# State-space layer: the residual summed by an identity product and copied by ScalarE, and half of the input projection put ahead of a sum over states

## The edit

The product of the identity and the residual becomes the first product into bank 7, so that this bank then holds the new residual. VectorE's sum (`add_resid`) goes; ScalarE copies the bank to the residual in chunk 1 of the next group, after the decays for chunk 2 and ahead of the SiLUs; VectorE keeps the statistics, in chunk 2 as before. After the last group ScalarE copies too. The second half of the input projection moves, in chunk 6, from behind `reduce(g, 5)` to ahead of it.

```diff
@@ -53,7 +53,7 @@
 PAIRED = (0, 1, 2, 3, 7)
 AT_SILU, AT_RANK, AT_RANK_OUT, AT_DT, AT_SOFTPLUS, AT_STEPS = 1, 2, 3, 3, 4, 5
 
-AT_GATE, AT_OUT, AT_RESID = 1, 1, 2
+AT_GATE, AT_OUT, AT_ANSWER, AT_STATS = 1, 1, 1, 2
 
 AT_NORMALISE, AT_TURN, AT_COPY, AT_IN, AT_PAD, AT_CONV = 0, 4, 5, 5, 6, 7
 OPENING = 1
@@ -833,6 +833,11 @@
                     act.activation(decay_ps(n)[:, :, 1:], delta[par].rearrange("p k (b s) -> p (k b) s", b=GB)[:, :, 1:],
                                    ACT.Exp, scale=a_neg[:, 2 * c + n:2 * c + n + 1]).then_inc(decay_ready, 1)
 
+            def answer(g):
+                act.wait_ge(ssm_ps, g + 1)
+                act.activation(resid[:, bass.ds(GB * g, GB), :], ps[0:S, 7, :].rearrange("p (b d) -> p b d", b=GB),
+                               ACT.Copy).then_inc(resid3_ready, 1)
+
             def step(g, par, more=True, before=True, turn_next=True):
                 for c in range(CHUNKS):
                     if more:
@@ -848,6 +853,8 @@
                         decays(g, c + 1, par)
                     elif more:
                         decays(g + 1, 0, 1 - par)
+                    if before and c == AT_ANSWER:
+                        answer(g - 1)
                     if not before and c == OPENING:
                         pad(1)
                     if more and c == AT_SILU:
@@ -887,6 +894,7 @@
             step(GROUPS - 3, 1)
             step(GROUPS - 2, 0, turn_next=False)
             step(GROUPS - 1, 1, more=False, turn_next=False)
+            answer(GROUPS - 1)
 
         @block.scalar
         def _(act):
@@ -1373,10 +1381,7 @@
                 dve.wait_ge(res_ready, KT * g + KT)
                 dve.tensor_tensor(yT, ps[:, 6, 0:KT * N].rearrange("p (k s) -> p k s", k=KT), silu_res[par], ALU.mult).then_inc(yT_ready, 1)
 
-            def add_resid(g):
-                dve.wait_ge(ssm_ps, g + 1)
-                r = resid[:, bass.ds(GB * g, GB), :]
-                dve.tensor_tensor(r, ps[0:S, 7, :].rearrange("p (b d) -> p b d", b=GB), r, ALU.add).then_inc(resid3_ready, 1)
+            def statistics(g):
                 dve.wait_ge(resid3_ready, g + 1)
                 for q in range(GB):
                     dve.bn_stats(stats[:, GB * g + q, :], resid[:, GB * g + q, :]).then_inc(stats_done, 1)
@@ -1387,8 +1392,8 @@
                     if before and c == AT_GATE:
                         gate(g - 1, 1 - par)
                     scans(g, c)
-                    if before and c == AT_RESID:
-                        add_resid(g - 1)
+                    if before and c == AT_STATS:
+                        statistics(g - 1)
                     if more and not turn_next and c == AT_EARLY:
                         dve.wait_ge(stats_done, 3 * B + EARLY_SEQS.stop)
                         dve_layernorm(dve, 5, EARLY_SEQS)
@@ -1418,7 +1423,7 @@
             step(GROUPS - 2, 0, turn_next=False)
             step(GROUPS - 1, 1, more=False, turn_next=False)
             gate(GROUPS - 1, 1)
-            add_resid(GROUPS - 1)
+            statistics(GROUPS - 1)
 
         @block.vector
         def _(dve):
@@ -1888,8 +1893,10 @@
 
             def skip(g, par, r):
                 if r == 0:
+                    pe.matmul(ps[0:S, 7, 0:GB * D].rearrange("p (b d) -> p b d", b=GB), ident[0:S, 0:S],
+                              resid[:, bass.ds(GB * g, GB), :], start=True, stop=False, skip_group_check=True)
                     pe.matmul(ps[0:S, 7, 0:GB * D].rearrange("p (b d) -> p b d", b=GB), ones2[:, 0:S],
-                              outskip_b.unsqueeze(1).broadcast_to([2, GB, D]), start=True, stop=False, skip_group_check=True)
+                              outskip_b.unsqueeze(1).broadcast_to([2, GB, D]), start=False, stop=False, skip_group_check=True)
                 for k in range(KT):
                     pe.matmul(ps[0:S, 7, r * D:(r + 1) * D], x3T[par][:, k, r * S:(r + 1) * S], skip_w[:, k, :], start=False,
                               stop=False, skip_group_check=True)
@@ -1922,6 +1929,8 @@
                         skip(g, par, 1)
                     if turn_next and c == AT_TURN:
                         turn(g + 2)
+                    if turn_next and c == AT_IN + 1:
+                        project_in(g + 2, par, 1)
                     if c > 0:
                         reduce(g, c - 1, par)
                     if more and c == AT_RANK:
@@ -1933,8 +1942,8 @@
                             pe.wait_ge(resid3_ready, g)
                         skip(g, par, 0)
                     if turn_next:
-                        if AT_IN <= c < AT_IN + 2:
-                            project_in(g + 2, par, c - AT_IN)
+                        if c == AT_IN:
+                            project_in(g + 2, par, 0)
                         if c == AT_CONV:
                             convolve(g + 2, (0,))
                     if not more:
```

## The program it belongs to

```python
# x = layernorm(h), 16 sequences of 113 rows, width 256; 16 states
x_in, res = split(x @ in_proj_w.T + in_proj_b)
xc = silu(causal_depthwise_conv(x_in, 4 taps) + conv_b)
delta, Bp, Cp = split(xc @ x_proj_w.T + x_proj_b)
delta = softplus(delta @ dt_proj_w.T + dt_proj_b)
ys = scan over rows of  s = exp(delta * A) * s + delta * Bp * xc
y = ((ys * Cp).sum(states) + xc * D_param) * silu(res)
h = h + y @ out_proj_w.T + out_proj_b + (x @ skip_proj_w.T + skip_proj_b)
```

## Baseline

| what | value |
|---|---|
| time, median of 3 (lowest to highest) | 747.88 us (744.7 to 751.26) |
| the profiled execution, its span | 745.19 us, 743.2 us |
| busy over the span: PE, DVE, ACT, POOL | 89%, 68%, 50%, 40% |
| 470 to 640 us: ACT's decays (L833) waited for DVE's scans | 44.3 us, 50 times |
| 470 to 640 us: DVE's drives (L1358) waited for PE's spread (L1867) | 3.4 us, 5 times |
| 470 to 640 us: PE's sums (L1885) waited for POOL's products (L531) | 10.6 us, 12 times |
| 470 to 640 us: ACT's two table loads of a group (L791, L799) | 1283 ns each |
| 470 to 640 us: DVE's statistics (L1382) x6 | 418 ns each |
| one group: DVE's gates (L1374) at its two ends, start | 490.81 and 519.05 us |
| the same group: DVE's statistics (L1382), start | 497.36 us |

### Profiler output for the unedited kernel

One profiled execution on the slowest core, in us unless ns is written; L12 is line 12 of the kernel. 1 busy time (PEld: TensorE's weight loads), 2 busy tenths in 40 slices (PEclk: granted clock), 3 DMA queues, 4 the chain that ended last, 5 costly groups with the idle time before them and its releaser, 6 DMA issues. The chain is left out here.

```text
span 743.2 us, 12680 instructions
## 1 busy us (share of the span) xinstructions
PE 662.8 (89%) x4153; PEld 482.3 (65%) x4153; DVE 508.4 (68%) x1319; ACT 370.8 (50%) x839; POOL 295.4 (40%) x249
## 2 busy tenths in 40 slices
PE   7799999998999998999996689899899985888785
PEld 5578888886566698999994556566566562444343
DVE  0678888887551225444215779999999999975986
ACT  0366676775311112222212666866866864724774
POOL 0011111110016103211211059889888886850526
PEclk9999999999999999999998899999999998998999
DMA  9900000000316137678624202202202202000003
GB/s 255 348 9 1 0 0 0 0 1 26 104 52 215 31 89 283 209 237 273 219 105 115 100 2 101 100 2 101 100 0 101 100 1 100 1 0 1 0 2 99
DMA packets 21007, 64.80 MB, mean 87 GB/s; under 512 B 4287, under 2 KB 12643, under 8 KB 16995
## 3 DMA queue, kind: packets, MB, share of 16 engines
q1 hardware_dynamic: 18851, 58.48, 23.3%
q0 software_dynamic: 2112, 5.77, 2.5%
HBM read 57.53 MB, written 6.70 MB: 86 GB/s over the span
## 5 line engine op out<-in xcount | busy, mean ns | idle before, releaser
L1368 DVE TENSOR_TENSOR_SCAN arena<-ps,arena 128x452 f32<-128x452 f32 x128 | 133.7, 1087 | 7.0 <-ACT ps L833 2.2
L531 POOL TENSOR_TENSOR arena<-arena 128x904 f32<-128x904 f32 x64 | 124.5, 1946 | 32.9 <-DVE arena L1368 28.6
L833 ACT ACTIVATE ps<-arena,sh_w 128x448 f32<-128x448 f32 x128 | 78.9, 631 | 57.5 <-DVE arena L1368 57.2
L1694 PE MATMUL ps<-work,arena 128*128 128x128 f32 x704 | 82.7, 276 | 2.5 <-DMA arena<-in_ex_w 2.5
L606 ACT ACTIVATE work<-ps,work 113x113 f32<-113x113 f32 x256 | 68.4, 395 | 31.0 <-DVE work L975 31.0
L1694 PEld LDWEIGHTS ps<-work,arena 128*128 128x128 f32 x704 | 80.9, 192 | 3.3 <-ACT work L680 2.8
L1358 DVE TENSOR_TENSOR arena<-arena,ps 128x904 f32<-128x904 f32 x64 | 69.0, 1079 | 10.2 <-PE ps L1867 10.1
L975 DVE CUSTOM_DVE_ANT_0 ps<-ps,const 113x113 f32<-113x113 f32 x256 | 60.5, 315 | 14.4 <-PE ps L1493 14.4
L470 POOL TENSOR_TENSOR xT<-work 128x452 f32<-128x452 f32 x16 | 15.1, 942 | 136.1 <-DVE work L961 136.1
L577 POOL DMA_INDIRECT answers_e<-work,slot_token x22 | 21.5, 979 | 116.3 <-DVE work L1145 116.0
L1885 PE MATMUL ps<-arena,const 128*128 128x452 f32 x96 | 43.5, 576 | 13.0 <-POOL arena L531 13.0
(11 more groups left out here) (269 smaller groups left out, 1350.0 us busy)
## 6 DMA issues: line engine op xcount, KB each, us to landing
arena<-in_ex_w SPq DMA_DIRECT2D x22, 1024.0 KB, 5.4
arena<-c_rows SPq DMA_DIRECT2D x8, 1808.0 KB, 6.5
arena<-in_ex_w SPq DMA_DIRECT2D x8, 512.0 KB, 7.6
rows_in<-xn SPq DMA_DIRECT2D x4, 448.0 KB
xn<-answers_e SPq DMA_DIRECT2D x4, 448.0 KB
out<-resid SPq DMA_DIRECT2D x8, 224.0 KB
arena<-in_patches SPq DMA_DIRECT2D x3, 576.0 KB, 6.1
sh_w<-in_sh_w SPq DMA_DIRECT2D x1, 1536.0 KB, 12.0
```

The costliest lines, as they stand in the source:

```text
L531: pool.tensor_tensor(read[kp], state[kp], c_all[par][:, 2 * c:2 * c + 2, :].unsqueeze(2).broadcast_to([P, 2, KT, N]), ALU.mult)\
L833: act.activation(decay_ps(n)[:, :, 1:], delta[par].rearrange("p k (b s) -> p (k b) s", b=GB)[:, :, 1:], ACT.Exp, scale=a_neg[:, 2 * c + n: ...
L1368: dve.tensor_tensor_scan(state[kp][:, n].rearrange("p k s -> p (k s)"), decay_ps(n).rearrange("p q s -> p (q s)"), drive[kp][:, n].rearran ...
L1694: last = pe.matmul(ps[:, bank, m * ETILE:(m + 1) * ETILE], held, xgT[par][:, k, :], start=k == 0, stop=k == KT - 1, skip_group_check=True)
```

## Measured

Run time went up by 0.54%.

The changed kernel took 750.95 us (median of 20 runs, 745.89 to 753.31), the kernel before 746.31 us (20 runs, 743.42 to 753.21). The ratio is 1.0054, 95% interval 1.0035 to 1.0072: 4.0 us slower, between 2.6 and 5.4.

The account below looks back on a forecast made before the run. VectorE was taken to bound the state-space layer. Per group 0.9 us lost less 0.66 won made 0.25 us, 1.2 us over five groups plus about 0.5 us at the ends: 749.5 us, range 743 to 754.

Parts of the forecast that it names:

- 0.25 us more per group: State-space layer, per group of two sequences: 0.9 us lost less 0.66 us won, 0.25 us slower.
- 0.15 us to spare: TensorE's spread for chunk 5: about 0.15 us of room before its drive product at 504.47 us.
- 0.9 us for this delay: Chunk 5: the identity product, 1.11 us, puts the spread at 504.9 us and its drive product 0.9 us later.
- ScalarE's chain: Decays of chunk 2 to chunk 3 without a gap: the new 0.55 us copy starts chunk 3's scan about 0.2 us later.
- taking the sum off VectorE buys little: VectorE's sum into the residual: its removal frees 0.81 us per group, but ScalarE's copy delays the scan of chunk 3.
- the 0.66 us taken as won: Next group's first drive product: the moved half of the projection takes away VectorE's wait of 0.66 us.
- 1.2 us for the five groups: Five groups at 0.25 us each: 1.2 us slower.
- 0.5 us for the groups at the ends: Groups at the two ends, where no wait is won: about 0.5 us more.
- The forecast's strongest way to a faster kernel: Spread not held back, VectorE keeps 0.81 and 0.66 us in some six groups: 739 us; over 1% faster had chance 0.09.

## Review

### Why the direction was right and the size short

The forecast was 749.5 us, 0.2% slower, with 0.25 us more per group; the kernel became 0.54% slower, with 0.44 us more per group. That 749.5 lies so near the measured 750.95 us is in part luck: the forecast added 1.6 us to a median of three runs, 747.88 us, and over 20 runs the kernel before took 746.31 us. The rise was 4.0 us (2.6 to 5.4).

**The main cause.** TensorE's new identity product stands in its stream ahead of the spread for chunk 5, the product that VectorE's drive product of that chunk reads. It takes 1.04 us there, and the spread had 0.23 us to spare: it started 0.62 us ahead of its drive product before, and 0.39 us ahead of it once the drive product waits. In the changed kernel that spread starts 14.09 us after the group's gate (the mark that groups are counted from) and not 13.04, and the drive product of chunk 5 starts at 14.48 us and not 13.66. With the same product put into an idle stretch of TensorE the groups were 28.21 us long and the kernel took 746.58 us, with it in its place 28.68 us and 750.95 us (ratios to the kernel before 0.9986 and 1.0054). With the product left out the groups were 28.21 us long, too. The forecast took 0.15 us to spare and 0.9 us for this delay; it is 0.82 us.

**ScalarE's chain.** Forecast: taking the sum off VectorE buys little, since ScalarE's copy delays the decays and the scan of chunk 3 starts 0.2 us later. It starts 0.39 us later: the copy took 0.60 us, a little more than the 0.55 us of the tile it was priced by, and waited 0.17 us for the output product. In the changed kernel this delay is hidden behind the later one of TensorE: with the copy moved behind the decays the scan came 0.77 us earlier and the groups kept 28.67 us. It shows when the product is gone: 28.21 us per group against 27.85 us in the kernel with only the projection moved. The Trainium skill, in "ScalarE: Activation LUTs", section "Table sets: the hidden batching unit", says that cheap functions such as copy are in every set, so that the copy calls for no table load of its own; the trace agrees, 7 loads on the line of the SiLUs before and 7 after.

**The step that failed: the 0.66 us taken as won, on top of the delay.** The forecast subtracted VectorE's whole wait at the next group's first drive product, as the gain of the moved half of the input projection. Two things were wrong in that. First, the gain can't be had in full. From the start of the last chunk's scan to the next gate run a scan, GpSimd's product and addition and TensorE's sum, one behind the other. That stretch took 6.96 us before, and 6.54 to 6.58 us in the changed kernel and in all six other variants. So it had 0.41 us to give, and the projection moved alone took the groups from 28.24 to 27.85 us, 0.39 us. No run made this chain shorter; that it is the limit is read from the rows. Secondly, the gain is not the projection's in the changed kernel: with the projection in its old place and the sum moved, the groups were 28.68 us long, as in the full change (143.05 against 142.88 us for five). A VectorE that is 0.8 us late no longer waits for that spread anyway, and its late last scan meets the same 6.55 us. So the changed group is 0.82 us longer at the drive product of chunk 5, 0.41 us shorter at its end and 0.03 us longer in between, which is +0.44 us; the forecast had 0.9 less 0.66. Term by term by the runs, from the kernel before: -0.39 us for the projection, +0.36 us for the sum going from VectorE to ScalarE, +0.47 us for the product in its place, +0.44 us together. These terms hold in this order only; with the sum moved first, that is +0.44 us and the projection 0.00.

**The whole kernel.** Five groups make +1.86 us, the opening group up to its first gate -0.37 us, and the group behind the five +0.32 us: 1.8 us of the 4.0 us measured (2.6 to 5.4). The forecast had 1.2 us for the five groups and 0.5 us for the groups at the ends. The last group, to the last gate, was 0.47 us shorter after the change, but in it TensorE's granted clock was 0.94 before and 1.00 after, so nothing is read from that. At the very end the traces show more. The changed kernel's last gate and what follows:

```profile
671.76 0.63 DVE L1382 TENSOR_TENSOR arena<-ps,arena 128x452 f32<-128x452 f32 x1 [3.36 <-PE ps L1885]
...
673.04 2.96 PE L1908 MATMUL ps<-sh_w,arena 128*113 128x256 f32 x8
...
676.04 0.60 ACT L838 ACTIVATE resid<-ps 113x512 f32<-113x512 f32 x1 [12.06 <-PE ps L1908]
676.66 0.43 DVE L1387 BATCH_NORM_STATS2 stats<-resid 113x6 f32<-113x256 f32 x1 [4.28 <-ACT resid L838]
```

The last output product (L1908) starts 1.28 us behind the gate and takes 2.96 us, before 0.69 and 1.98 us, and from the gate to the statistics are 4.90 us, before 3.43 us. The granted clock from 1 us ahead of that gate to 6 us behind it was 0.76, before 1.00, though in the 7 us ahead of that stretch TensorE had been about as busy (3.73 us, before 3.83). That is 1.5 us more on the path in this one trace. The same fall was there in the other kernels with the copy in chunk 1 (0.76 in each, the one without the product among them), to 0.82 with the copy in chunk 2 and the product kept, and not in the kernel before, the one with the projection moved alone, nor the one with neither product nor early copy (1.00). One trace of each doesn't tell the change's doing from chance. Over whole runs the granted clock was no lower after the change: a median of 0.966 in the 20 runs, and 0.963 in 31 runs of the kernel before. So about 2 us of the 4.0 stay unattributed. With the projection moved alone it is alike: five groups give 2.0 us, and the whole kernel was 3.6 us faster (1.6 to 5.5).

**What didn't happen.** The forecast's strongest way to a faster kernel, 739 us, had the spread for chunk 5 come in time and VectorE keep both 0.81 us of the sum and its wait of 0.66 us in six groups. The spread was held back, ScalarE would have held the scan in any case, and the end of a group had only 0.41 us to give.

### What to carry to other kernels

Where two engines are both busy over 90% of a steady stretch, price a move by the chains that cross between them, not by the busy time it takes from one: walk from the moved instruction to the next point where the two meet, and ask how much room the other chain has there. Two gains that are read off different waits of one loop may live on the same idle time; then one of them is worth nothing once the other has spent it, and running the two halves alone shows it. A wait can be won only down to the next chain that ends there: here 0.66 us of waiting gave 0.39 us. The added product was free in a stretch where its engine waited for a third one (28.21 us per group with it and without it), and cost 0.47 us, nearly half its length, a few instructions later.

The Trainium skill, in "Perfetto Trace Analysis", section "Identifying the Most-Contended Engine", names the engine with the highest occupancy as the one to optimise first; TensorE it judges by its arithmetic rate and its weight loads, not by the busy time of its matmuls. Here that is VectorE: in 29.00 us of one group before it was busy 27.27 us, TensorE 26.54 us in matmuls and 17.53 us in weight loads. Yet with the projection already moved and no identity product, giving VectorE's sum to ScalarE made a group 0.36 us longer. The same page's next step, under "Optimization Strategy", to look at the gaps and at what ended them, is the one that this case bears out.

### What the runs showed of the hardware that was not expected

TensorE's clock fell in the middle of the busiest stretch. In the kernel with the product in chunk 2, one of the groups was 28.51 us and not 28.21 us long. Its windows (busy us of each engine, then the granted clock, DMA share and GB/s):

```profile
core 0: us, PE busy (x) PEld busy (x) DVE busy (x) ACT busy (x) POOL busy (x), PEclk, DMA share, GB/s
495.00:502.00 7.00, 6.83 (x26) 3.25 (x24) 5.64 (x8) 6.94 (x14) 5.14 (x5) 1.00 0.00 0
502.00:509.00 7.00, 7.00 (x24) 4.10 (x23) 6.54 (x8) 6.70 (x15) 6.84 (x6) 0.76 0.71 268
```

In the seven microseconds ahead TensorE had been busy 6.83 us, and yet the next seven had a mean granted clock of 0.76: it was 0.50, the lower of the two levels of 1.2 and 2.4 GHz, from 504 to 506 us, and 1.00 again from 507 us. The skip products there took 1.82 and 1.87 us where they otherwise take 1.12 and 1.03 us. One group later (523.5 to 537.5 us) TensorE had again been busy 6.83 of the seven microseconds ahead, and the clock stayed at 1.00. The Trainium skill, in "TensorE: Matmul & The Clock Gate", section "What's actually happening", has activity release the throttle; here the clock fell behind activity, and no run here shows why.

A switch of ScalarE's tables cost 1.28 us on the path. In the changed kernel the load starts at 497.50 us, 0.02 us behind the copy, and the SiLU at 498.79 us, right behind the load. The Trainium skill, in "ScalarE: Activation LUTs", section "What ACT_TABLE_LOAD costs", has 1283 ns for the load and about 1380 ns more for a drain, 2.66 us in all. The trace agrees on the load and shows no drain.
